# The loops of all stages of an attention and expert layer written out as straight programs

**Profile.** One profiled execution on the slowest core, in us unless ns is written; L12 is line 12 of the kernel. 1 busy time (PEld: TensorE's weight loads), 2 busy tenths in 40 slices (PEclk: granted clock), 3 DMA queues, 4 the chain that ended last, 5 costly groups with the idle time before them and its releaser, 6 DMA issues. The chain is left out here.

```text
span 3994.0 us, 89827 instructions
## 1 busy us (share of the span) xinstructions
PE 3600.7 (90%) x29508; PEld 1893.1 (47%) x29509; DVE 3173.9 (79%) x5212; ACT 2419.9 (61%) x2796; POOL 453.2 (11%) x711
## 2 busy tenths in 40 slices
PE   8799999999999999999999999999995776799970
PEld 8644444444444444444444444444441443478860
DVE  6689999899989899999998989899971663344447
ACT  3238877677878778787787868777872111133330
POOL 3302000000000000000000000000000235032226
PEclk9869999899989899999998989999995887999985
DMA  5623221111212211221211212122113643433338
GB/s 167 159 32 60 36 41 30 29 28 36 35 29 32 36 33 28 39 32 29 41 30 29 36 29 34 29 38 33 28 18 122 217 172 106 147 124 114 116 124 281
DMA packets 127847, 277.21 MB, mean 69 GB/s; under 512 B 31472, under 2 KB 34704, under 8 KB 119200
## 3 DMA queue, kind: packets, MB, share of 16 engines
q1 hardware_dynamic: 102912, 198.73, 22.7%
q0 software_dynamic: 19888, 64.35, 5.3%
q10 hardware_dynamic: 4608, 8.39, 0.6%
HBM read 185.17 MB, written 85.01 MB: 68 GB/s over the span
## 5 line engine op out<-in xcount | busy, mean ns | idle before, releaser
L643 DVE TENSOR_REDUCE blockmax<-ps_m 128x1 f32<-128x512 f32 x4096 | 2575.2, 686 | 221.3 <-PE ps_m L528 219.4
L625 ACT ACTIVATE probs<-ps_s 128x1024 f32<-128x1024 f32 x2048 | 2099.5, 1025 | 653.8 <-PE ps_s L582 587.9
L550 PE MATMUL ps_o<-probs,vs 128*32 128x256 f32 x16384 | 1373.4, 408 | 12.5 <-POOL vs L446 10.9
L582 PE MATMUL ps_s<-qT,kT 50*128 50x512 f32 x4096 | 1069.1, 517 | 44.8 <-issue 43.2
L528 PE MATMUL ps_m<-kT,qT 48*128 48x512 f32 x4096 | 921.5, 428 | 30.0 <-DMA kT<-scratch_k_parts 27.3
L582 PEld LDWEIGHTS ps_s<-qT,kT 50*128 50x128 f32 x4096 | 396.1, 190 | 945.2 <-issue 823.3
L528 PEld LDWEIGHTS ps_m<-kT,qT 48*128 48x128 f32 x4096 | 676.3, 195 | 76.8 <-DVE blockmax L643 46.5
L550 PEld LDWEIGHTS ps_o<-probs,vs 128*32 128x32 f32 x16384 | 330.4, 110 | 563.2 <-issue 377.5
L454 POOL CAST negparts<-negmax 128x16 fp32r<-128x16 f32 x64 | 12.6, 196 | 1837.1 <-DVE negmax L651 1837.1
L789 PE MATMUL ps_w<-wo,attnT 128*128 128x512 f32 x256 | 128.1, 648 | 67.7 <-DMA gate<-in_gate_wT 34.1
L1445 DVE TENSOR_TENSOR moe_hid<-ps_mu,moe_gated 128x256 f32<-128x256 f32 (+1 forms) x120 | 50.4, 420 | 145.7 <-PE ps_mu L1342 145.7
(11 more groups left out here) (164 smaller groups left out, 2333.7 us busy)
## 6 DMA issues: line engine op xcount, KB each, us to landing
kT<-scratch_k_parts SPq DMA_DIRECT2D x384, 128.0 KB, 4.3
qT<-scratch_q_parts SPq DMA_DIRECT2D x384, 64.0 KB, 3.9
scratch_y_slots<-moe_y SPq DMA_DIRECT2D x40, 512.0 KB, 2.8
scratch_q_parts<-stage SPq DMA_DIRECT2D x32, 512.0 KB, 6.3
xt<-in_xT SPq DMA_DIRECT2D x8, 1024.0 KB, 5.7
scratch_attnT<-result SPq DMA_DIRECT2D x256, 32.0 KB
attnT<-scratch_attnT SPq DMA_DIRECT2D x8, 1024.0 KB
inv<-scratch_sums SPq DMA_DIRECT2D x32, 256.0 KB
```

Source lines behind the costliest of these rows:

```text
L550: last = nc.tensor.matmul(ps_o[32 * j:32 * j + 32, part * (CH // 2):(part + 1) * (CH // 2)], vs[r % 2][:, s, :], probs[s % NR][:, col:col ...
L582: last_mm = nc.tensor.matmul(ps_s[h][:, half * CH:(half + 1) * CH], kT[r][rows, s * P:(s + 1) * P], qT[r][rows, h * CH:(h + 1) * CH], star ...
L625: nc.scalar.activation(probs[s % NR][:, h * 2 * CH:(h + 1) * 2 * CH], ps_s[h][:, :], ACT.Exp).then_inc(probs_ready, 1)
L643: nc.vector.reduce_max(blockmax[par][:, u, kb:kb + 1], bank("max", m)[:, :], AX.X)\
```

**Timings so far.**

| | before |
|---|---|
| median of three runs | 4003.13 us (3969.41 to 4023.97) |
| the profiled execution | 3995.76 us, its span 3994.0 us |
| instructions in it | 89827 |
| mean granted clock of TensorE | 0.916 |
| TensorE matmul busy | 3600.7 us (90%) |
| VectorE busy | 3173.9 us (79%) |
| ScalarE busy | 2419.9 us (61%) |
| GpSimd busy | 453.2 us (11%) |
| instruction queues q8 and q14 | 4.29 MB in 262 packets, 1.45 MB in 177 |
| attention stage, by its lines | about 250 to 3020 us |
| routed experts | about 3500 to 3870 us |
| final sum | about 3890 to 3994 us |

**Task.**

```python
x = L0_attn_x                                   # (2, 2048, 512)
q = rope((x @ wq).reshape(B, T, 32, 16)); k = rope((x @ wk).reshape(B, T, 8, 16)); v = (x @ wv).reshape(B, T, 8, 16)
k, v = repeat(k, 4), repeat(v, 4)
weights = softmax(einsum('bhtd,bhsd->bhts', q, k) / sqrt(16), axis=-1)
out = einsum('bhts,bhsd->bhtd', weights, v).reshape(B, T, C) @ wo
x = layernorm(x + out)
# experts: top 2 of 8 by sqrt(softplus(x @ gate_w.T)) + gate_b, weights from the scores
for e in range(8):
    y = y + (cw[:, e] * silu(x @ w1[e].T) * (x @ w3[e].T)) @ w2[e].T
z = (silu(x @ sw1.T) * (x @ sw3.T)) @ sw2.T
x = layernorm(x + y + z)
```

**Change tried.** The helpers that ran the middle bodies in a hardware loop now call the body once for each value of the counter, in Python, so that each engine's program is straight from its first to its last instruction. `n` is a Python number in every body: addresses and the values that waits compare with are constants. `bodies3` gets the name `unrolled`. Nothing else changes: bodies, order of work, buffers and semaphores are as before.

```diff
 def per_body(eng, count, emit):
 
-    emit(0, True)
-    if count > 1:
-        with eng.Fori(1, count) as n:
-            emit(n, False)
-
-
-def bodies3(eng, count, emit):
-
-    emit(0, True, count == 1)
-    if count > 2:
-        with eng.Fori(1, count - 1) as n:
-            emit(n, False, False)
-    if count > 1:
-        emit(count - 1, False, True)
+    for n in range(count):
+        emit(n, n == 0)
+
+
+def unrolled(eng, count, emit):
+
+    for n in range(count):
+        emit(n, n == 0, n == count - 1)
...
-            bodies3(pe, BODIES, body)
+            unrolled(pe, BODIES, body)
...
@@ shared_expert, SyncE
-            if BODIES > 1:
-                with sp.Fori(0, BODIES - 1) as n:
-                    body(n, False)
-            body(BODIES - 1, True)
+            for n in range(BODIES):
+                body(n, n == BODIES - 1)
...
@@ routed_experts
         def bodies(eng, emit):
 
-            emit(0, True, BODIES == 1)
-            if BODIES > 2:
-                with eng.Fori(1, BODIES - 1) as n:
-                    emit(n, False, False)
-            if BODIES > 1:
-                emit(BODIES - 1, False, True)
+            for n in range(BODIES):
+                emit(n, n == 0, n == BODIES - 1)
```

More of the change, by code:

```diff
@@ L224, in body @@
                         fill(t - LAG, (u - LAG) % TILES, n, first or u < LAG)
-            bodies3(act, BODIES, body)
+            unrolled(act, BODIES, body)
             for u in range(TILES - LAG, TILES):
@@ L305, in body @@
                     nc.vector.tensor_tensor(pairs(r, 1), heads(pr[1]), heads(pr[3]), ALU.add).then_inc(rotated, 1)
-            bodies3(dve, BODIES, body)
+            unrolled(dve, BODIES, body)
             for u in range(TILES - LAG, TILES):
@@ L426, in body @@
                         place_shift(i + 1, (r + 1) % U)
-            bodies3(sp, BODIES, body)
+            unrolled(sp, BODIES, body)
             store(NI - 1, (NI - 1) % 2)
@@ L494, in body @@
                         widen(r * PIECES, min((r + 1) * PIECES, len(pieces)))
-            bodies3(pool, BODIES, body)
+            unrolled(pool, BODIES, body)
         @block.tensor
```

**Effect.** Faster: a run takes 4.3% less time than it did.

The straight kernel takes 3830.19 us (median of 4 runs, 3822.61 to 3833.2) where the kernel before takes 4005.73 us (median of 4 runs, 3969.41 to 4023.97). The ratio is 0.957, with a 95% interval of 0.9501 to 0.9639: faster by 4.3%. The spread of the runs went from 55 us to 11 us.

What follows compares the result with a forecast made beforehand. Attention, some 2770 of 3994 us, has TensorE and VectorE nearly full, so only losses at loop ends can go: 4003 - 139 (attention's jumps) - 5 (other stages' loops), about 3860 us, range 3815 to 3910 us.

Steps and rivals of the forecast that it cites:

- plain stretches gain nothing from constants: Attention away from loop ends: constants instead of registers gain nothing, 192 TensorE instructions in 20 us with constants, 194 looped.
- the loss of the thirteen jumps is about 139 us: Attention, TensorE's 13 waits at loop ends: instructions missing around them price waits and low clock at about 139 us, all removed.
- the low clock is a consequence of the wait: Attention, behind most of TensorE's 13 waits: clock at 0.50 for 10 to 45 us, read as following from the wait.
- the wait is the fetch of the jump's target: Attention, TensorE's 13 waits of some 3.3 us, 43.2 us in all: the jump back, whose target has to be fetched.
- VectorE and ScalarE only "run dry with" TensorE: Attention, at TensorE's 13 waits: VectorE and ScalarE run dry with TensorE; no size of their own given.
- the sum had 144: Whole kernel: the gains subtracted from 4003 us, 139 us for attention's jumps and 5 us for other stages' loops.
- the loops of the other stages give 5 us: Stages outside attention: their short loops may give 5 us; routed experts run TensorE at 99% and clock 1.00 through their jumps.
- The rival, that code fetched straight would be exposed: Large instruction queue: 262 packets exposed 1 us each, adding 262 us, ending near 4120 us; slower by over 2% given 0.03.

**Why the prediction was right, and where it was short.**

The forecast was 3860 us, in a range of 3815 to 3910 us. The measured time is 3830.19 us against 4005.73 us before.

**The main cause.** In attention, TensorE, ScalarE and VectorE work in turn with few buffers between them, and each of them had a loop of 14 rounds. At each of the 13 jumps back TensorE stood still for 3.3 us (3.9 us on average where it alone jumped) and ScalarE and VectorE for some 2.7 us (seen where TensorE had no loop), and behind the idle time TensorE went on at clock 0.50 for 3 to 44 us. A jump cost 10.5 us in all. With these three programs straight and every other loop of the kernel kept, it took 3836.38 us, practically the time of the fully straight kernel. With TensorE's loop alone put back into the straight kernel, it took 3981.12 us.

**That plain stretches gain nothing from constants: right.** A 20 us window of attention away from the jumps has 194 TensorE instructions with registers and 193 with constants. With two bodies in a round of TensorE's loop, so as many registers and 6 jumps instead of 13, the loss fell from 136.5 to 64.6 us.

**That the loss of the thirteen jumps is about 139 us: right.** It was read from the instructions missing in windows around the jumps. The 63 items of attention that hold the jumps went from 2732.6 to 2596.3 us, 136.3 us less, in one execution of each kernel; that the two sums meet within 3 us is partly luck, as the medians of the kernel before spread by more. The waits are 43.2 us of that. The remaining 93 us are the low clock.

**That the low clock is a consequence of the wait: right, and shown without a jump.** A straight kernel in which TensorE waited 13 times for 2.8 us on a GpSimd memset lost 149.4 us in the 63 items, of which 36.3 us were the waits, and its clock stood at 0.50 behind them. With pauses of 1.1 us the clock stayed at 1.00, and the loss was 11.9 us.

**That the wait is the fetch of the jump's target: it fits all traces, though the fetch was not isolated.** In the routed experts the looped kernel takes 3 packets of code on the large instruction queue in 300 us, and the straight one 22: that body stays on the core, and its jumps leave no wait of TensorE for "issue" (matmul busy 99%). In attention the looped kernel takes 12 packets in 150 us, so the body isn't kept, and each jump leaves 3.3 us. With TensorE's attention loop alone put back into the straight kernel the queue took 276 packets instead of 237, three more for each of the 13 jumps. The Trainium skill, Runtime: NRT & Kernel Launch, section Instruction fetch mechanics, says that a taken branch to code outside what the engine holds makes it fetch before it can go on, and that code is otherwise fetched ahead in blocks of 16 KiB. The trace agrees, with 3.3 us at each jump of the body that is fetched anew and no such wait at the body that stays.

**That VectorE and ScalarE only "run dry with" TensorE: wrong.** The prediction put the wait down to TensorE's jump alone. The other two have jumps of their own and stop at them. With TensorE straight in attention and the other loops kept, the kernel took 3980.98 us, 1.0% less than the kernel before by the ratio (interval 0.5% to 1.5%) and 0.4% by the medians, where the change as a whole made 4.3%; ScalarE and VectorE waited 26.4 and 32.3 us for nothing that the profile shows, and TensorE 28.6 us for VectorE. In the profile before this can't be seen, since the three stops fall together, and the idle time of the two is put down to TensorE. The stops don't add: over the 63 items TensorE's loop alone cost 136.5 us, the others alone 141.7, and all together 136.3, in one execution each. Because the change removes them all, the sum came out right with the wrong single cause.

**The last item of attention: missing from the sum.** The traces differ by 162.5 us where the sum had 144. The missing term is the last item of attention, 63.5 us at clock 0.55 in the profiled execution before and 38.5 us at clock 1.00 after. No jump stands there. TensorE waited 1.7 us for the load of that item's shifts, and the clock stood at 0.50 from there to the end of the item; in the kernel after and in six further kernels, four of them with the full or half loss of the jumps, that wait was 0.3 us and the clock stayed at 1.00. So the 25 us belong to that one execution and not to the loops. The medians differ by 176 us, but those of the kernel before moved between 3983.63 and 4005.73 us from one set of runs to the next.

**That the loops of the other stages give 5 us: right in size, but in another place.** In the one pair of traces everything after attention gave 1.6 us. Over all of them, the three kernels with loops there took 952.3 to 952.6 us from the end of attention on, and the five without 947.3 us on average (943.1 to 950.7). Nearly all of it is in the routed experts, which the prediction held to be untouched by their jumps: from the first to the last copy of their inputs they took 353.9 to 355.5 us with loops and 349.2 to 350.5 us without, about 0.7 us for each of their 7 jumps. TensorE's waits there were of 0.2 us for VectorE, seven in all (1.7 us); the rest of the difference isn't traced to single instructions.

**The rival, that code fetched straight would be exposed: wrong.** Straight code is fetched at nearly the same rate as the looped code was, 11 packets in 150 us of attention against 12, and no wait for "issue" stands on TensorE's matmuls there. The 1 us for each packet by which this rival was priced was an assumption; no run shows it.

**What to carry to other kernels.**

Where engines hand work to each other through few buffers, look for waits for "issue" that come once in a loop's round, and compare the instruction queues there: here a body that was fetched anew in each round cost 10.5 us at each jump, and one that stayed on the core at most about 0.7 us, so the first is the one to make straight or to give longer rounds. Count what follows the wait too, since a stop of TensorE of 2.8 us cost 11.5 us through the clock while one of 1.1 us cost 0.9 us. Make all engines of such a ring straight at once: TensorE's loop left alone cost the whole price, the loops of the others left without TensorE's cost it too, and taking TensorE's away showed almost nothing. ScalarE's and VectorE's were not tried one by one.

**What the runs showed of the hardware.**

The low clock outlasts its cause by far and by varying lengths. In the kernel before, TensorE was busy for 20.00 of 20.00 us in the window at 780 us and had clock 0.50 in all of it, behind a stop of some 3 us between 760 and 770 us; behind another stop, near 945 us, the clock was down for so short a time that the window shows 0.91. In all, behind the 13 stops of that execution, it was down for 3 to 44 us at a time. The varying length fits the spread of the runs: kernels with 13 long stops spread over 39 to 99 us (4 to 25 runs each), those without over 10 to 11 us (4 runs each). What ends the low clock, the runs don't tell.

Not every stop brings it. Behind 13 stops of 1.1 us it never came, and behind one of 1.7 us (the load of the last item's shifts) it did. In the kernel in which TensorE alone had no loop, it came behind 12 of the 13 waits for VectorE of some 2.2 us, and not behind the one near 2008 us, 2.1 us long. Behind the 13 pauses of 2.8 us and the 13 jumps of the kernel before it came each time.

A pause made by a memset on GpSimd (3.51 us for 128 x 4096 fp32, 1.80 us for 128 x 2048) is a plain way to price a stop of another engine in an otherwise unchanged kernel. The Trainium skill, TensorE: Matmul & The Clock Gate, section HAM oscillation — how this bites in real kernels, describes matmuls that restart cold, at half clock, behind each wait for DMA of about 3 to 5 us. The pauses of 2.8 us agree, with 116 instructions in 20 us at clock 0.50 where 186 ran ahead of the pause; here a wait of 1.7 us was followed by it too.
